# A rotary attention kernel: row maxima folded into the stacked queries, the causal mask added by VectorE, one program block, weight roundings moved

### Which function is being tuned?

```python
q = apply_rope((xn @ wq + bq).reshape(B, S, 16, 16))
k = apply_rope((xn @ wk + bk).reshape(B, S, 16, 16))
v = (xn @ wv + bv).reshape(B, S, 16, 16)
scores = einsum('bshd,bthd->bhst', q, k) / sqrt(16)
scores = where(causal, scores, -inf)
probs = softmax(scores, axis=-1)
out = einsum('bhst,bthd->bshd', probs, v).reshape(B, S, 256)
return out @ wo + bo + residual
```

### Which lines change?

- The query-major pass has no mask matmul. VectorE reads each head's scores and a mask, and one instruction adds them and takes the maximum (32 instructions instead of 24).
- The three parts of minus the maximum are written into spare rows of the stacked queries, against rows of ones in the stacked keys. The matmuls that added them in the key-major pass are gone; ScalarE and VectorE each copy two heads' parts.
- For the first three stages the sums of the probabilities are turned to one column per head, so that the reciprocal works on 128x8 instead of 128x256, and eight matmuls spread the inverses. The scaling comes a stage later.
- GpSimd takes over the residual and the low parts of these stages' outputs.
- Both layers run in one block. GpSimd clears the first attention's semaphores during the first experts, and the other engines wait for one semaphore.
- The high and low parts of four chunks (16 to 19) are made during the first experts, those of two more (high) at the start of the second attention.

```diff
+NEXT = 4
...
-R_KC, R_KS, R_QC, R_QS, R_SUM, R_HEAD, R_N = 0, 512, 1024, 1536, 2048, 2176, 2180
-M_ID, M_ONE, M_Q, M_K, M_N = 0, 128, 640, 1152, 1664
+R_KC, R_KS, R_QC, R_QS, R_SUM, R_HEAD, R_ONES, R_ROW, R_N = 0, 512, 1024, 1536, 2048, 2176, 2180, 2181, 2185
+M_ID, M_Q, M_K, M_N = 0, 128, 896, 1408
...
             act.activation(h_hi[c % HB][:, :], h[c % HB][:, :], ACT.Copy).then_inc(s["h_hi"], 1)
-            if c + look in rounded:
-                stream.high(act, first_chunk + c + look)
+            if c in rounded:
+                stream.high(act, first_chunk + rounded[c])
             if c + ahead < chunks:
...
@@ -1063,8 +1070,33 @@
         pool.memset(vs[:, :, :, DH1 + 1:], 0.0)
         pool.memset(mparts[:, :, :, :], 0.0)
         pool.memset(vs[:, :, :, DH1:DH1 + 1], 1.0).then_inc(s["pad"], 1)
+        pool.wait_ge(s["rot_lo"], 2)
         pool.wait_ge(s["xhat"], 1)
         pool.tensor_tensor(xhat[:, :, :], xhat[:, :, :], x[:, :, :], ALU.add).then_inc(s["xsum"], 1)
+
+        def residual():
+            pool.wait_ge(s["xsum"], 1)
+            for q in range(NS):
+                pool.tensor_scalar(pa[:, q, :], xhat[:, per_slot * q, :], pick(per_slot * q), None, ALU.mult).then_inc(s["picked"], 1)
+            for q in range(NS):
+                pool.tensor_scalar(pb[:, q, :], xhat[:, per_slot * q + 1, :], pick(per_slot * q + 1), None, ALU.mult).then_inc(s["picked"], 1)
+            pool.wait_ge(s["picked"], 2 * NS)
+            pool.tensor_tensor(pa[:, :, :], pa[:, :, :], pb[:, :, :], ALU.add).then_inc(s["picked"], 1)
+            pool.wait_ge(s["picked"], 2 * NS + 1)
+            pool.tensor_tensor(xo[:, :, :], pa[:, :, :], rows[:, D:2 * D].unsqueeze(1).broadcast_to([P, NS, D]), ALU.add).then_inc(s["residual"], 1)
+
+        def low(t):
+            pool.wait_ge(s["o_hi"], t + 1)
+            pool.tensor_tensor(o_lo[:, t, :], o_t[t % 2][:, :], o_hi[:, t, :].bitcast(f32), ALU.subtract).then_inc(s["o_lo"], 1)
+
+        residual()
+        stream.low(pool, CH0 + NEXT, 3)
+        stream.low(pool, CH0 + NEXT + 1, 3)
+        low(0)
+        stream.low(pool, CH0 + NEXT + 2, 3)
+        low(1)
+        low(2)
+        stream.low(pool, CH0 + NEXT + 3, 3)
 
     def scalar(act):
...
+        for c in range(CH0 + NEXT, CH0 + RING - 2):
+            stream.high(act, c)
         act.wait_ge(s["k_rot"], 1)
         act.activation(krot_hi[:, :], krot[:, :], ACT.Copy).then_inc(s["rot_hi"], 1)
         act.wait_ge(s["q_rot"], 1)
@@ -1086,7 +1120,7 @@
 
         def k_stacked(t):
             act.wait_ge(s["ks_psum"], t + 1)
-            act.activation(k_stack[t % 3][:, :], stacks, ACT.Copy).then_inc(s["ks"], 1)
+            act.activation(k_stack[t % 3][:, :], stacks, ACT.Identity, bias=rope[:, R_ONES:R_ONES + 1]).then_inc(s["ks"], 1)
 
...
             act.wait_ge(s["mT_psum"], t + 1)
-            act.activation(mT[t % 2][:, :], misc.bitcast(bf16)[:, 0:TQ], ACT.Copy).then_inc(s["mT"], 1)
+            for hh in range(HPT // 2):
+                act.activation(max_rows(t, hh), max_turned(hh), ACT.Copy).then_inc(s["mT"], 1)
 
...
             act.wait_ge(s["ot_psum"], NT * t + NT * at.stop // TQ)
-            if t >= 1:
-                act.wait_ge(s["o_t"], t)
-            act.activation(o_raw[:, at], outs(t, at), ACT.Copy).then_inc(s["o_raw"], 1)
+            if t >= 2:
+                act.wait_ge(s["o_t"], t - 1)
+            act.activation(o_raw[t % 2][:, at], outs(t, at), ACT.Copy).then_inc(s["o_raw"], 1)
 
         def finished_hi(part):
             t, at = PARTS[part]
             act.wait_ge(s["o_t"], part + 1)
-            act.activation(o_hi[:, t, at], o_t[:, at], ACT.Copy).then_inc(s["o_hi"], 1)
+            act.activation(o_hi[:, t, at], o_t[t % 2][:, at], ACT.Copy).then_inc(s["o_hi"], 1)
 
         k_stacked(0)
...
                 if t == LAST and u == 5:
-                    finished_hi(t - 1)
                     finished_raw(LAST)
                 exps(t, u)
                 if u == 1 and t >= 1:
@@ -1137,10 +1171,11 @@
                     q_stacked(t + 2)
                 if u == 4 and t + 1 < NST:
                     maxima_turned(t + 1)
-                if u == 5 and 1 <= t < LAST:
-                    finished_hi(t - 1)
-                if u in (0, 5 if t < LAST else 2):
-                    stream.high(act, CH0 + 2 * t + (u > 0))
+                if u == (5 if t < LAST else 4) and t >= 2:
+                    finished_hi(t - 2)
+                if (t, u) in ((2, 5), (3, 2)):
+                    stream.high(act, CH0 + RING + t - 4)
+        finished_hi(LAST - 1)
         finished_raw(LAST + 1)
...
-        def picked(out, of, last_op):
-
-            for q in range(NS):
-                step.beside(dve.tensor_scalar(pa[:, q, :], of[:, per_slot * q, :], pick(per_slot * q), None, ALU.mult))
-            dve.wait_ge(s["chain"], step.n)
-            for q in range(NS):
-                last = dve.scalar_tensor_tensor(out[:, q, :], of[:, per_slot * q + 1, :], pick(per_slot * q + 1), pa[:, q, :], ALU.mult, ALU.add)
-            last_op(last)
 
...
             dve.wait_ge(s["score_psum"], NU * t + m + 1)
-            dve.tensor_reduce(mx[:, slot, hh[0]:hh[-1] + 1], parted(bank(2 + m % 2), len(hh)), AX.X, ALU.max).then_inc(s["max"], 1)
+            seen = (slot + 1) * per_slot * P
+            later = conb[:, M_Q + slot * per_slot * P:M_Q + slot * per_slot * P + seen]
+            for e, h in enumerate(hh):
+                score = parted(bank(2 + m % 2), len(hh))[:, e, :]
+                last = dve.tensor_tensor_reduce(score, score, later, 1.0, -BIG,
+                                                ALU.add, ALU.max, mx[:, slot, h:h + 1])
+            last.then_inc(s["max"], 1)
 
         def maxima_split(t):
...
 
-        def scaled(part):
+        def maxima_turned(t):
+            dve.wait_ge(s["mT_psum"], t + 1)
+            for hh in range(HPT // 2, HPT):
+                dve.tensor_copy(max_rows(t, hh), max_turned(hh)).then_inc(s["mT_dve"], 1)
+
+        def inverse(t):
+            dve.wait_ge(s["sum_psum"], t + 1)
+            dve.reciprocal(row_inv[:, :, :].rearrange("p s h -> p (s h)"), row_sums).then_inc(s["recip"], 1)
+
+        def scaled(t):
+            dve.wait_ge(s["inv_psum"], t + 1)
+            if t >= 2:
+                dve.wait_ge(s["o_lo"], t - 1)
+            dve.tensor_tensor(o_t[t % 2][:, :], o_raw[t % 2][:, :], spread_inv, ALU.mult).then_inc(s["o_t"], 1)
+
+        def scaled_last(part):
             t, at = PARTS[part]
             dve.wait_ge(s["sum_psum"], part + 1)
             dve.reciprocal(rinv[:, at], sums_at(part)).then_inc(s["recip"], 1)
             dve.wait_ge(s["recip"], part + 1)
-            if t >= 1:
-                dve.wait_ge(s["o_lo"], t)
-            dve.tensor_tensor(o_t[:, at], o_raw[:, at], rinv[:, at], ALU.mult).then_inc(s["o_t"], 1)
-
-        def low(part):
+            dve.wait_ge(s["o_lo"], t - 1)
+            dve.tensor_tensor(o_t[t % 2][:, at], o_raw[t % 2][:, at], rinv[:, at], ALU.mult).then_inc(s["o_t"], 1)
+
+        def low_last(part):
             t, at = PARTS[part]
             dve.wait_ge(s["o_hi"], part + 1)
-            dve.tensor_tensor(o_lo[:, t, at], o_t[:, at], o_hi[:, t, at].bitcast(f32), ALU.subtract).then_inc(s["o_lo"], 1)
-
-        def residual():
-
-            dve.wait_ge(s["xsum"], 1)
-            picked(xo, xhat, step)
-            step(dve.tensor_tensor(xo[:, :, :], xo[:, :, :], rows[:, D:2 * D].unsqueeze(1).broadcast_to([P, NS, D]), ALU.add))
+            dve.tensor_tensor(o_lo[:, t, at], o_t[t % 2][:, at], o_hi[:, t, at].bitcast(f32), ALU.subtract).then_inc(s["o_lo_last"], 1)
 
         q_stacked(0)
         for m in range(NU):
             maxima(0, m)
         maxima_split(0)
-
-        dve.wait_ge(s["pad"], 1)
+        maxima_turned(0)
+
         for m in range(2):
             dve.wait_ge(s["v_psum"], m + 1)
...
-                        scaled(t - 1)
-                    else:
-                        residual()
+                if u == 3 and t >= 2:
+                    scaled(t - 2)
                 if u == 4 and t + 2 < NST:
                     q_stacked(t + 2)
-                if u == 5 and t >= 1:
-                    low(t - 1)
-        scaled(LAST)
-        low(LAST)
-        scaled(LAST + 1)
+                if u == 4 and t >= 1:
+                    inverse(t - 1)
+                if u == 4 and t + 1 < NST:
+                    maxima_turned(t + 1)
+                if u == 5 and t == LAST:
+                    scaled(t - 1)
+        dve.wait_ge(s["residual"], 1)
+        scaled_last(LAST)
+        low_last(LAST)
+        scaled_last(LAST + 1)
         added(dve, 0)
-        low(LAST + 1)
+        low_last(LAST + 1)
...
             for e, h in enumerate(hh):
-                pe.matmul(out[:, e, :], q_stack[t % 3][:, h, slot * P:(slot + 1) * P], k_stack[t % 3][:, 0:seen],
-                          start=(e == 0), stop=False, skip_group_check=True)
```

(208 more changed lines are left out.)

49 lines of the change are left out of this document (9 added, 40 removed).

### Where does the old version spend its time?

How to read it: one execution, slowest core, us unless ns; L and a number is a source line. 1 busy time by engine, 2 the same in 40 slices (tenths; PEclk the granted TensorE clock), 3 DMA queues, 4 the chain that set the end, 5 groups by cost and what they waited for, 6 DMA issues and landing times.

```text
span 269.3 us, 4560 instructions; the slowest of 8 cores (264.9 to 269.3 us)
## 1 busy us (share of the span) xinstructions
PE 241.7 (90%) x1681; PEld 189.8 (70%) x1681; DVE 183.9 (68%) x411; ACT 125.9 (47%) x248; POOL 111.4 (41%) x104
## 2 busy tenths in 40 slices
PE   6698598799999999997699799999888989999994
PEld 2677375387787888897277355655565979999994
DVE  4696476859796758462787757677475979974482
ACT  3474945233435353431312436684823637666441
POOL 6424780110998445300131030632810339998300
PEclk9799889999999999999799959999999999999998
DMA  5999300590023232338200000000008903660001
GB/s 131 266 306 310 133 2 0 215 261 4 0 66 109 66 113 71 107 99 223 90 0 0 0 2 0 4 1 0 2 0 225 290 14 102 171 177 24 2 0 39
DMA packets 10165, 24.41 MB, mean 91 GB/s; under 512 B 1824, under 2 KB 3360, under 8 KB 10016
## 3 DMA queue, kind: packets, MB, share of 16 engines
q1 hardware_dynamic: 10144, 24.13, 30.4%
HBM read 23.86 MB, written 0.26 MB: 90 GB/s over the span
## 4 chain that ended last, share of the span: by engine, by line
PE 35%; DVE 12%; ACT 2%; issue 2%; DVEq 0%; ACTq 0%
PE psum L70 7%; PE psum L71 7%; PE psum L72 6%; PE psum L1404 3%; PE psum L1379 2%; PE psum L1420 2%; PE psum L1407 2%; DVE a_mx L1238 1%; DVE a_rinv L1258 1%; PE psum L1382 1%; PE psum L797 1%; PE psum L1409 1%; PE psum L79 1%; PE psum L1355 1%; DVE x_gat L729 1%
## 5 line engine op out<-in xcount | busy, mean ns | idle before, releaser
L163 POOL TENSOR_TENSOR ring_lo<-ring_raw,ring_hi 128x256 fp32r<-128x256 f32 (+2 forms) x72 | 83.4, 1190 | 103.8 <-ACT ring_hi L157 69.9
L70 PE MATMUL psum<-x_xT_hi,ring_hi 128*128 128x256 f32 (+1 forms) x166 | 56.8, 342 | 0.4 <-POOL ring_lo L163 0.4
L71 PE MATMUL psum<-x_xT_lo,ring_hi 128*128 128x256 f32 (+1 forms) x166 | 53.6, 323 | 0.0
L72 PE MATMUL psum<-x_xT_hi,ring_lo 128*128 128x256 f32 (+1 forms) x166 | 53.5, 322 | 0.0
L753 DVE TENSOR_TENSOR x_h_lo<-x_h,x_h_hi 128x256 fp32r<-128x256 f32 (+1 forms) x41 | 41.5, 1012 | 1.2 <-ACT x_h_hi L678 1.1
L660 ACT ACTIVATE x_sil<-psum 128x256 f32<-128x256 f32 (+1 forms) x41 | 18.9, 467 | 45.1 <-PE psum L72 45.1
L729 DVE TENSOR_TENSOR x_gat<-psum,x_sil 128x256 f32<-128x256 f32 (+1 forms) x41 | 21.5, 525 | 24.3 <-PE psum L72 23.6
L157 ACT ACTIVATE ring_hi<-ring_raw 128x768 fp32r<-128x768 f32 x41 | 33.7, 840 | 2.9 <-DMA ring_raw<-in_f 2.7
L70 PEld LDWEIGHTS psum<-x_xT_hi,ring_hi 128*128 128x128 f32 x166 | 31.5, 190 | 3.0 <-POOL ring_lo L163 0.7
L72 PEld LDWEIGHTS psum<-x_xT_hi,ring_lo 128*128 128x128 f32 x166 | 31.2, 188 | 2.8
L71 PEld LDWEIGHTS psum<-x_xT_lo,ring_hi 128*128 128x128 f32 x166 | 31.3, 188 | 2.3
(11 more groups left out here) (303 smaller groups left out, 433.0 us busy)
## 6 DMA issues: line engine op xcount, KB each, us to landing
ring_raw<-in_f SPq DMA_DIRECT2D x41, 384.0 KB, 4.1
l_rope<-in_rope SPq DMA_DIRECT2D x1, 1090.0 KB, 9.3
e_sel<-in_sel SPq DMA_DIRECT2D x1, 800.0 KB, 14.7
l_w_raw<-in_w SPq DMA_DIRECT2D x1, 768.0 KB, 4.2
con<-in_con SPq DMA_DIRECT2D x1, 528.5 KB, 9.1
x<-in_x SPq DMA_DIRECT2D x2, 256.0 KB, 3.2
a_w_raw<-in_w SPq DMA_DIRECT2D x1, 512.0 KB, 7.7
e_sel<-in_sel SPq DMA_DIRECT2D x1, 512.0 KB, 9.4
```

Of the source, the lines that this page charges most:

```text
L70: pe.matmul(out, w_hi, x_hi, start=first, stop=False, skip_group_check=True)
L71: pe.matmul(out, w_hi, x_lo, start=False, stop=False, skip_group_check=True)
L72: return pe.matmul(out, w_lo, x_hi, start=False, stop=last, skip_group_check=True)
L163: last = pool.tensor_tensor(self.of(c).lo[:, part], self.of(c).raw[:, part], self.of(c).hi[:, part].bitcast(f32), ALU.subtract)
```

### How long did it take before?

| | before |
|---|---|
| time, median of 3 runs | 270.76 us (270.13 to 270.97) |
| the profiled execution's own time | 271.06 us |
| its span (slowest core, core 6) | 269.3 us |
| PE busy, share of the span | 241.7 us, 90% |
| DVE busy | 183.9 us, 68% |
| ACT busy | 125.9 us, 47% |
| POOL busy | 111.4 us, 41% |

### What was predicted before the run?

TensorE was taken to set the pace. Three stages 6.0, last stage 1.0 and boundary 2.0, less 0.5 for roundings and 0.7 at the start, give 7.8 us: 270.8 to 263.0 us, between 258.5 and 267.5.

### Did it help?

New time over old: 1.0087, so slower.

The changed kernel is slower. Its median is 273.57 us against 270.76 us, and the ratio is 1.0087, with a 95% interval of 1.0056 to 1.0117. Executions in which cores of one die were granted a lower clock (0.81 to 0.89, where the other die's cores had 0.95 to 0.98; three of nine here, at 281 to 282 us; two of ten and one of six in the first two experiments) are in the medians and not in the ratios.

The account below looks back on a forecast made before the run.

Parts of the forecast that it names:

- The boundary: Between first experts and second attention: 2.0 of the 2.4 us in which nothing runs on VectorE go.
- late roundings: ScalarE's roundings of chunks 18 and 19 wait for their load before the last hidden tile: 0.5 us back.
- The start: Start of the attention: VectorE's first readings and the split copies stand alone on the path, giving 0.7 us back.
- The three stages: Attention stages beside a query-major pass: fewer TensorE matmuls save 2.0 us each, 6.0 us together.
- VectorE's load (7 of 8 us): In a stage VectorE needs about 7 us, below the 8 us that TensorE needs.
- 60% of 13.5 us: Three stages: of 7.2 and 6.3 us of overlapping removed matmuls, about 60% counts: 8 us, 2.7 a stage.
- The last stage: Final attention stage, with no query-major pass beside it: 1.0 us gained.
- The risk that was named: Add-and-reduce takes twice a plain reduction; VectorE needs 11 us a stage, TensorE's clock drops: about 274 us; any slowdown 0.08.

Follow-up runs that it names:

- the first two experiments: Changed kernel with GpSimd's later work held behind the first split: 270.69 us (ratio 1.0010); changed kernel with VectorE's scaling ahead of the last readings: 268.95 us (0.9954).

### Why was the prediction wrong?

The forecast was 263.0 us, 7.8 us faster; the kernel became 0.87% slower. The main cause of the outcome is three stalls that the change made by where it put work, two of them between GpSimd and VectorE. These two cost 3.3 us at the start of the attention (2.29 us at the split of the first maxima, 1.05 us behind the boundary). In the third stage TensorE waits 2.41 us for a scaling that stands last in VectorE's order, and then runs at the lower clock for a while; with the scaling moved ahead, the third and the last stage together fell from 24.8 to 21.0 us. With one wait added for GpSimd and that scaling moved ahead, 266.28 us are measured (ratio 0.9853, 0.9821 to 0.9885): the stalls turned a gain of 1.5% into a loss. Of the 10 us between forecast and measurement, 6 us are what these two repairs gave back (1.0087 to 0.9853); the other 4 us are mostly a gain of the stages that was sized too high, and the stall behind the boundary.

**The boundary** was said to give 2.0 us and to cost 0.5 through late roundings. VectorE's idle time there fell from 2.37 to 0.11 us, so this gain was right. The cost can't be seen: the first experts ended 0.07 us later on average, and that mean lies anywhere from 125.6 to 126.5 us in the six kernels that share this code. What was not seen is that the barrier had also set when GpSimd's fills ran. Before, GpSimd's fills ran from 128.64 to 129.94 us, beside an addition with one PSUM input (0.69 us, and 0.68 for the next one, at 130.62, with no fill beside it) and the statistics (0.75 us for two beside them and 0.75 for the two at 132.47); after, they start 2 us later in VectorE's sequence, since GpSimd is busy until 127.60 us with low parts of weights that the change put ahead of them, and they hold up two tiny additions. These take 0.17 and 0.16 us in the kernel before:

```profile
128.64 0.90 POOL L1063 MEMSET a_vs<- 128x960 f32 x1 [16.07 <-POOLq L1601]
129.48 0.31 POOL L1064 MEMSET a_mparts<- 128x256 bf16 x1
129.73 0.21 POOL L1065 MEMSET a_vs<- 128x64 f32 x1
130.48 0.17 DVE L1163 TENSOR_SCALAR a_ve<-a_mv 128x2 f32<-128x2 f32 x1
```

There the fills are over (129.94) when the addition starts at 130.48. With both repairs and the fills moved to after the rotations, the stretch from the boundary to the rotated queries went from 18.16 to 17.03 us.

**The start** was said to cost 0.7 us, through the readings and the split copies standing alone. The readings cost nothing (4.91 us from first score to split, before and after), and the loss was 2.29 us, of another kind. The prediction counted the residual's move to GpSimd as relief for VectorE only, and put its price at nothing. That was the failed step. The residual and the low parts of two weight chunks ran on GpSimd from 144.19 to 157.07 us without a gap, across the very instructions that TensorE waits for. With GpSimd's last residual addition and what follows it held back until the split was done, the four instructions took 0.84 us again instead of 3.1, and the stretch 5.81 us instead of 8.10.

**The three stages** were said to give 6.0 us. They took 31.06 us together instead of 30.19, a loss of 0.9. Two things failed here. One is the third stage's stall, 2.41 us; the prediction looked at VectorE's load (7 of 8 us) and not at its order. A total below TensorE's doesn't tell that the instruction TensorE needs comes early enough. The other is the size of the gain. With both repairs the three stages take 9.67 + 9.63 + 8.21 = 27.5 us, 2.7 us less than before and not 6.0. The matmuls of the maxima and of the mask were counted at 60% of 13.5 us, 2.7 us a stage; along the chain of waits before, each pair of maxima matmuls, 0.27 us each by the mean in the earlier trace rows, fills 0.23 us, and a short mask 0.12:

```profile
169.76 0.42 PE psum L1404
170.19 0.23 PE psum L1407 x2
170.42 0.11 PE psum L1409
170.53 0.24 PE psum L1379
170.77 0.12 PE psum L1382
```

Six times 0.23 and four times 0.12 with two times 0.24 make 2.3 us. The inverses' spread adds 0.6 us of matmuls, and the third stage gained about the difference, 1.7 us (9.87 to 8.21 us), near the 2.0 us forecast. The second gained only 0.6, and so did the first or little more where the clocks are alike (9.40 to 9.75 us against 10.3, at a granted clock of 0.82 to 0.84). The forecast gave all three the gain of a stage that TensorE alone paces. Once TensorE has less to do, the chain of the second stage runs through the copies of the next stacked keys and queries on ScalarE and VectorE. This is that chain in the kernel after:

```profile
170.39 0.47 issue
170.85 0.69 ACT a_k_stack L1123
171.54 0.04 issue
171.59 0.39 PE psum L1397
...
172.52 0.47 issue
172.98 0.84 ACT a_q_stack L1130 x2
...
173.92 0.88 DVE a_q_stack L1258 x2
```

This new limit hides part of the mask's removal too. With both repairs and the mask put back on TensorE, the second stage grew by 0.4 us and not by the 1 us that the masks filled before, and TensorE's wait for the stacked keys in it fell from 0.74 to 0.33 us; the third stage grew by 0.4 us as well, and the kernel's time did not change measurably (266.80 against 266.28 us, ratios 0.9856 and 0.9853). No run took the copies off the chain, so how much each of them costs stays open.

**The last stage** was said to give 1.0 us. In the changed kernel it gave 0.05. It has no wait for a scaling there, but its first microseconds run at the low clock that the third stage's wait left behind (0.50 from 185.3 to 188.7 us on one core, whose last stage begins at 186.2). With the scaling moved ahead the clock was 1.00 throughout, and the stage gave 0.8 (13.55 to 12.75 us), near the forecast.

**The risk that was named**, an instruction of twice the price, did not come. The instruction with the mask has a mean of 0.58 us over both its sizes, against 0.69 us for a plain reduction. The slowdown came on a road that the prediction did not name.

**The clock** has a part that no experiment isolated. Stage one of the kernel before took 9.22 us on a core whose granted clock was 1.00 there, 10.37 us on one with 0.84, and 11.77 us on one with 0.71. In the changed kernel it took 10.38 us at 0.69 on one core. So stage one has fewer matmuls and takes as long, at a lower clock. TensorE idles longer ahead of it in the changed kernel, 4.2 us at the first split against 1.7 before. Yet the length of that wait alone doesn't settle the clock: with 1.96 us of it, and the same code up to there, the stage averaged 10.09 us with GpSimd's wait alone added, where five cores were granted 0.67 in it, and 9.67 us with both repairs, where one core was. So 0.4 us between these two kernels belong to neither edit.

### What carries over to other kernels?

Before work goes to an idle GpSimd, look at which VectorE instructions on the critical path will run beside it: here the tiny one that opens the split, from SBUF, took 1.07 us instead of 0.19 and ended 0.04 us after GpSimd's addition, while readings of PSUM beside GpSimd's multiplications took 0.70 us, once 0.73, against 0.69 to 0.70 with GpSimd idle. Check, for every instruction that is moved or delayed by a stage, what stands before it in the order of its engine and who waits for it; busy sums don't show that (VectorE was busy 6.54 of the 11.16 us of stage three, in which TensorE waited 2.41 us for it). Price pipelined matmuls by their share of the chain of waits, not by their overlapping durations (here 0.23 us a pair, at 0.27 us each), and ask which engine sets the pace once they are gone.

### What did the runs show of the hardware?

The add-and-maximum over scores in PSUM with a bfloat16 mask in SBUF appears in the traces as two instructions, the work (0.69 to 0.73 us for 512 columns, 0.43 to 0.47 for 256) and a read of its accumulator (0.14 us, in two places 0.08). At the start of the attention the eight of them (four of 512 columns, four of 256) fill 4.34 us on core 6 of the kernel after, from the first's start to the last's end, and the six plain maxima of 512 fill 4.23 us on core 6 of the kernel before, 0.23 us of it a wait for TensorE. From the first score matmul to the split's start it is 4.91 us in both. In the kernel with GpSimd's later work behind the split those of 512 columns took 0.70 us, once 0.73, beside GpSimd's multiplications, which run from 147.25 us on; in stage two of the kernel after, where GpSimd is idle, they take 0.69 to 0.70 us:

```profile
148.16 0.70 DVE L1269 CUSTOM_DVE_ANT_0 psum<-psum,conb 128x512 f32<-128x512 f32 x1 [1.52 <-PE psum L1422]
148.78 0.14 DVE L1269 DVE_READ_ACCUMULATOR2_ANT a_mx<- 128x1 f32 x1
148.78 0.73 DVE L1269 CUSTOM_DVE_ANT_0 psum<-psum,conb 128x512 f32<-128x512 f32 x1
```

The readings of 256 columns behind them took 0.43 to 0.47 us beside GpSimd's addition (150.97 to 152.24 us); in stage two of the kernel after they take 0.43 to 0.47 us as well.

GpSimd's fills, whose rows show no input, held up VectorE's additions of epsilon. On core 6 these two instructions took 1.57 and 1.32 us beside the fills in the kernel after, 0.17 and 0.16 us in the kernel before, where the fills were over, and 0.36 and 0.15 us with both repairs and the fills moved (the 0.36 end at 127.69, a low part of GpSimd at 127.66). In the kernel after the three fills follow one another from 127.53 to 128.83 us, and the two additions end at 128.85 and 128.86.

TensorE's wait in stage three came with a lower clock on some cores, and there the stage lost more than the wait. In the kernel with GpSimd's later work behind the split, stage three with its wait of 2.41 us took 10.75 us on a core that kept a granted clock of 1.00, and 12.55 us on one with 0.81; with the scaling moved ahead and no such wait it took 8.22 us on all eight cores, at 1.00.
